# A preactivation block with a per-image depthwise convolution: its small products moved to other PSUM columns, ScalarE, VectorE and GpSimd reordered, the first image loaded in strips

**Trace summary.** One profiled execution on the slowest core, in us unless ns is written; L12 is line 12 of the kernel. 1 busy time (PEld: TensorE's weight loads), 2 busy tenths in 40 slices (PEclk: granted clock), 3 DMA queues, 4 the chain that ended last, 5 costly groups with the idle time before them and its releaser, 6 DMA issues.

```text
span 839.5 us, 25005 instructions
## 1 busy us (share of the span) xinstructions
PE 674.2 (80%) x11138; PEld 301.0 (36%) x11138; DVE 733.3 (87%) x678; ACT 582.3 (69%) x834; POOL 566.3 (67%) x421
## 2 busy tenths in 40 slices
PE   0388798888888888888898878888888888888992
PEld 0133343334333333343333333433333333333440
DVE  4759998999979998999999998889978899788853
ACT  4567786777767786777777876777766778667730
POOL 5877677677757876776768767667866667657500
PEclk9989999999989999999999999899989899888995
DMA  9926999999989999999999999889989899888555
GB/s 381 429 122 271 387 368 387 367 394 407 397 341 370 405 409 384 396 404 405 388 385 378 421 401 404 345 348 413 406 373 378 341 373 388 366 343 340 226 226 226
DMA packets 19019, 304.24 MB, mean 362 GB/s; under 512 B 2240, under 2 KB 2400, under 8 KB 2528
## 3 DMA queue, kind: packets, MB, share of 16 engines
q1 hardware_dynamic: 18912, 302.64, 89.0%
HBM read 151.64 MB, written 150.99 MB: 360 GB/s over the span
## 4 chain that ended last, share of the span: by engine, by line
DVE 41%; PE 35%; issue 8%; ACT 6%; POOL 5%; POOLq 0%; ACTq 0%
DVE x_sb L428 18%; DVE strip_max L380 16%; PE ab_ps L507 10%; PE ab_ps L495 8%; PE c_ps L520 7%; PE ab_ps L479 7%; DVE shift L400 4%; ACT fields L324 3%; ACT f_sb L313 2%; POOL pairs L239 2%; POOL pairs L233 2%; ACT squares L297 1%; DVE neg_var L403 1%; PE ab_ps L540 1%; DVE var_eps L406 1%
## 5 line engine op out<-in xcount | busy, mean ns | idle before, releaser
L233 POOL TENSOR_TENSOR pairs<-x_sb 128x1152 f32<-128x1152 f32 x128 | 336.3, 2639 | 186.6 <-ACT pairs L304 179.6
L428 DVE SCALAR_TENSOR_TENSOR x_sb<-c_ps,zbias,x_sb 128x1536 f32<-128x1536 f32 x192 | 347.0, 1807 | 68.8 <-PE c_ps L520 68.5
L297 ACT ACTIVATE squares<-x_sb,ref 128x1536 bf16<-128x1536 f32 x192 | 301.3, 1570 | 67.6 <-issue 50.1
L380 DVE TENSOR_REDUCE strip_max<-x_sb 128x3 f32<-128x1536 f32 x192 | 332.9, 1737 | 0.0
L520 PE MATMUL c_ps<-fields,tapw 32*128 32x384 f32 x1536 | 187.9, 551 | 20.6 <-DVE x_sb L428 17.0
L495 PE MATMUL ab_ps<-f_sb,stw 128*32 128x294 f32 x1536 | 125.6, 464 | 66.7 <-DVE ref L391 49.3
L479 PE MATMUL ab_ps<-x_sb,w_fold 128*32 128x480 f32 (+2 forms) x1536 | 175.9, 577 | 0.4 <-issue 0.3
L507 PE MATMUL ab_ps<-s_sb,const_sb 32*32 32x288 f32 x6144 | 156.3, 414 | 22.3 <-issue 21.8
L239 POOL TENSOR_TENSOR pairs<-pairs 128x1152 f32<-128x1152 f32 x64 | 168.9, 2639 | 5.0
L324 ACT ACTIVATE fields<-ab_ps 128x1152 f32<-128x1152 f32 x64 | 72.4, 1132 | 112.7 <-PE ab_ps L507 112.7
L507 PEld LDWEIGHTS ab_ps<-s_sb,const_sb 32*32 32x32 f32 x6144 | 86.4, 103 | 92.1 <-issue 37.0
(11 more groups left out here) (40 smaller groups left out, 215.8 us busy)
## 6 DMA issues: line engine op xcount, KB each, us to landing
x_sb<-x_in SPq DMA_DIRECT2D x64, 2304.0 KB, 14.8
x_out<-x_sb SPq DMA_DIRECT2D x64, 2304.0 KB, 8.9
const_sb<-const_in SPq DMA_DIRECT2D x1, 545.0 KB, 8.8
w_sb<-w_in SPq DMA_DIRECT2D x1, 64.0 KB, 8.3
vec_sb<-vec_in SPq DMA_DIRECT2D x1, 2.5 KB, 8.6
wf_sb<-wf_in SPq DMA_DIRECT2D x1, 16.0 KB, 7.9
```

Of the source, the lines that this page charges most:

```text
L233: nc.gpsimd.tensor_tensor(pairs[:, j * q:(j + 1) * q], x[:, j * q:(j + 1) * q], x[:, (j + 2) * q:(j + 3) * q], ALU.add).then_inc(pairs_rea ...
L297: nc.scalar.activation(squares[k % 2][:], strip(h, j), ACT.Square, bias=ref[:, m % NX:m % NX + 1], scale=-1.0, accum_out=stats[:, m % 2, 6 ...
L380: nc.vector.tensor_reduce(strip_max[:, p, :], blocks, AX.XY, ALU.max).then_inc(maxed, 1)
L428: nc.vector.scalar_tensor_tensor(part, c_ps[:, :, 0:GPIX], zbias[:], part, ALU.add, ALU.add).then_inc(c_added, 1)
```

**Old kernel.**

| | before |
|---|---|
| median of 3 runs | 838.29 us |
| the profiled execution, its own time | 841.3 us |
| span of its trace | 839.5 us |
| busy: VectorE / TensorE / ScalarE / GpSimd | 733.3 / 674.2 / 582.3 / 566.3 us |
| mean granted TensorE clock | 0.941 of full speed |
| HBM read and written | 151.64 and 150.99 MB, 360 GB/s over the span |

**Reference program.**

```python
def _L0_conv_ref(x, w1, b1, wk, bk, b_adap, w_fuse, b_fuse):   # x: 32 x 128 x 96 x 96, Cm = 32, K = 3
    f = jax.nn.relu(_conv1x1(x, w1, b1))                        # 128 -> 32 channels
    pooled = x.reshape(N, C, K, H // K, K, W // K).max(axis=(3, 5))
    g = jax.nn.relu(_conv1x1(pooled, w1, b1))                   # nine numbers per image and channel
    W_dyn = wk[None, None, :, None, None] * g[:, :, None, :, :] + bk[None, None, :, None, None]
    y = lax.conv_general_dilated(f.reshape(1, N * Cm, H, W), W_dyn.reshape(N * Cm, Cm, K, K), ...,
                                 feature_group_count=N).reshape(N, Cm, H, W) + b_adap[None, :, None, None]
    return _conv1x1(y, w_fuse, b_fuse)                          # 32 -> 128 channels

out = x + _L0_conv_ref(_gn(x), ...)   # _gn: 32 groups of 4 channels, mean and variance over group and image
```

**Modification.**

- The small products move from `ab_ps[:, 3]` to columns of `c_ps` that `conv_c` (columns 0 to 383) leaves free. TensorE waits for the additions of the groups before it ahead of each, and VectorE reads them between the wait for a `conv_c` group and its addition.
- Of the variance chain VectorE keeps the first reduction; difference, square, variance and epsilon go to GpSimd, ten steps there instead of six.
- GpSimd adds the quarters in a running sum (`sums`, two buffers), with the weights' chain after the first of three additions; ScalarE's sum of `sums` moves from the end of a step to the front of the next, ahead of `take_f`.
- Squares are taken in two pieces of a half instead of three.
- The first image is loaded in six strips, each with its own semaphore; the weights are loaded from ScalarE's queue; the last half is stored in three groups.

```diff
+SQUARES = 2
+QPIX = HPIX // SQUARES
+SUMPIX = HPIX // 4
+AHEAD = 3
+EARLY = 4
...
-        gate_ps = ab_ps[:, 3, 0:TAPS + 1]
-        stat_ps = ab_ps[:, 3, 0:12]
-        ref_ps = ab_ps[:, 3, 16:17]
-        zb_ps = ab_ps[:, 3, 20:21]
-        tapw_ps = ab_ps[:, 3, 128:128 + P]
+        gate_ps = c_ps[:, 3, 400:400 + TAPS + 1]
+        stat_ps = c_ps[:, 3, 416:424]
+        ref_ps = c_ps[:, 3, 428:429]
+        zb_ps = c_ps[:, 3, 432:433]
+        tapw_ps = c_ps[:, 0, 384:384 + P]
...
+            def here(eng, h, first, last):
+                if h < HALVES:
+                    for j in range(first // 16, (last + 15) // 16):
+                        eng.wait_ge(x_first[3 * h + j], 16)
+                else:
+                    eng.wait_ge(x_loaded[h % SLOTS], loads(h))
...
         def _(sp):
-            load(0)
-            sp.dma_start(const_sb[:], const_d).then_inc(w_loaded, 16)
...
-            for h in range(1, SLOTS):
+            for h in range(HALVES):
+                for j in range(3):
+                    sp.dma_start(strip(h, j), dram(x_d, h)[:, j * SPIX:(j + 1) * SPIX]
+                                 ).then_inc(x_first[3 * h + j], 16)
+            for h in range(HALVES, SLOTS):
                 load(h)
-            for h in range(STEPS):
+            for h in range(STEPS - 1):
                 store(h)
                 if 1 <= h and h - 1 + SLOTS < STEPS:
                     load(h - 1 + SLOTS)
...
+            for g in range(GROUPS):
+                store_group(STEPS - 1, g)
...
         def _(pool):
+            def sum_quarter(h, j):
+                if j == 1:
+                    here(pool, h, 0, 2 * CROWS)
+                    wait(pool, totalled, h - 1)
+                else:
+                    pool.wait_ge(summed, sums_before(h) + j - 1)
+                to = sums[h % 2][:, 0:SUMPIX]
+                nc.gpsimd.tensor_tensor(to, quarter(h, 0) if j == 1 else to, quarter(h, j), ALU.add
+                                        ).then_inc(summed, 1)
...
             def fold_weights(m):
-                pool.wait_ge(var_ready, m + 1)
+                pool.wait_ge(mean_ready, m + 1)
...
+                then(nc.gpsimd.tensor_tensor(shift, mean, ref[:, m % NX:m % NX + 1], ALU.subtract), m, 1)
+                then(nc.gpsimd.tensor_tensor(shift2, shift, shift, ALU.mult), m, 2)
+                then(nc.gpsimd.tensor_tensor(var, square_mean, shift2, ALU.subtract), m, 3)
+                then(nc.gpsimd.tensor_tensor(v, var, eps, ALU.add), m, 4)
...
+            for t in range(1, STEPS):
                 n, k = t // HALVES, t % HALVES
+                ahead = t + AHEAD < STEPS
+                if ahead:
+                    sum_quarter(t + AHEAD, 1)
+                if k == 1 and n + 1 < N:
+                    fold_weights(n + 1)
+                if ahead:
+                    sum_quarter(t + AHEAD, 2)
+                    sum_quarter(t + AHEAD, 3)
...
         def _(act):
+            nc.scalar.dma_start(const_sb[:], const_d).then_inc(w_loaded, 16)
...
+            for h in range(HALVES):
+                square(h, 0)
+                square(h, 1)
+                total(h)
+            square(2, 0)
+            square(2, 1)
             act.wait_ge(f_zeroed, 1)
+            for t in range(STEPS):
+                if 1 <= t and t + AHEAD - 1 < STEPS:
+                    total(t + AHEAD - 1)
+                take_f(t)
+                if t + AHEAD < STEPS:
+                    square(t + AHEAD, 0)
+                take_st(t)
                 if t == 0:
+                    total(2)
+                if t + AHEAD < STEPS:
+                    square(t + AHEAD, 1)
+                take_fields(t)
...
         def _(dve):
             def take_stats(m):
                 dve.wait_ge(stat_summed, m + 1)
+                nc.vector.tensor_reduce(pooled[:, m % 2, TAPS:TAPS + 2],
+                                        stat_ps.rearrange("p (s k) -> p s k", s=2), AX.X, ALU.add
                                         ).then_inc(mean_ready, 1)
-                nc.vector.tensor_tensor(shift[:], mean, ref[:, m % NX:m % NX + 1], ALU.subtract
-                                        ).then_inc(shift_ready, 1)
...
+            for t in range(STEPS + 1):
                 n, k = t // HALVES, t % HALVES
+                ahead, c = t + AHEAD < STEPS, t >= 1
+                product(t - 1, 0)
+                if k == 1 and n + 1 < N:
                     take_stats(n + 1)
                 if c:
                     add(t - 1, 0)
+                if ahead:
+                    strip_maximum(t + AHEAD, 0)
+                product(t - 1, 1)
+                if k == 0 and n + 2 < N:
+                    take_ref(n + 2)
                 if c:
                     add(t - 1, 1)
+                if ahead:
+                    strip_maximum(t + AHEAD, 1)
+                product(t - 1, 2)
+                if k == 1 and n + 1 < N:
+                    take_gates(n + 1)
+                if k == 0 and n < N:
+                    take_tapw(n)
                 if c:
                     add(t - 1, 2)
+                if ahead:
+                    strip_maximum(t + AHEAD, 2)
...
         def _(pe):
             def project(t):
                 pe.wait_ge(f_ready, NA * (t + 1))
-                if k == 0:
-                    pe.wait_ge(tapsel_ready, n + 1)
-                elif n < N - 1:
-                    pe.wait_ge(var_ready, n + 2)
...
+            for t in range(STEPS + 1):
                 n, k = t // HALVES, t % HALVES
+                ab, c = t < STEPS, t >= 1
+                if ab:
+                    for u in range(NA):
+                        conv_a(t, u)
+
+                wait(pe, c_added, GROUPS * (t - 1))
+                if k == 0 and n < N:
+                    pe.wait_ge(tapsel_ready, n + 1)
+                if k == 1 and n + 1 < N:
+                    sum_stats(n + 1)
+                if c:
+                    conv_c(t - 1, 0)
+                if ab:
+                    project(t)
+
+                wait(pe, c_added, GROUPS * (t - 1) + 1)
+                if k == 1 and n + 1 < N:
+                    pe.wait_ge(mean_ready, n + 2)
+                if k == 0 and n + 2 < N:
+                    sum_ref(n + 2)
+                if c:
+                    conv_c(t - 1, 1)
+                if ab:
+                    spread(t)
+
+                wait(pe, c_added, GROUPS * (t - 1) + 2)
+                if k == 0 and n + 2 < N:
+                    pe.wait_ge(ref_ready, n + 3)
+                if k == 1 and n + 1 < N:
+                    sum_gates(n + 1)
+                if k == 0 and n < N:
                     sum_tapw(n)
                 if c:
                     conv_c(t - 1, 2)
```

More of the change, by code:

```diff
@@ L21 @@
 HPIX = PIX // HALVES
+HROWS = HGT // HALVES
 SLOTS = NX * HALVES
@@ L48 @@
 AVG4, AVGP, SEL, SELT, MASKS, MASKT, KILLW, ONES, MISC = 0, 128, 256, 640, 768, 864, 960, 992, 1088
[L49 to L61, removed]
+NCONST = 1091
 def conv_kernel(nc, x_d, w1_d, vec_d, wf_d, const_d, out_d):
@@ L79, in conv_kernel @@
         fields = [sb(f"fields{i}", [P, CPIX]) for i in range(2)]
-        z_sb = sb("z_sb", [P, CHUNKS, GPIX])
-        squares = [sb(f"squares{i}", [P, SPIX], bf16) for i in range(2)]
-        pairs = sb("pairs", [P, HPIX // 2])
+        squares = sb("squares", [P, QPIX], bf16)
+        sums = [sb(f"sums{i}", [P, 2 * SUMPIX]) for i in range(2)]
         tapw = sb("tapw", [P, P])
@@ L100, in conv_kernel @@
         one_half_more = const_sb[:, MISC + 1:MISC + 2]
+        eps = const_sb[:, MISC + 2:MISC + 3]
         vec_sb = sb("vec_sb", [P, 5])
@@ L131, in conv_kernel @@
         zb_ready = sem("zb_ready")
+        x_first = [sem(f"x_first{i}") for i in range(STRIPS)]
         x_loaded = [sem(f"x_loaded{i}") for i in range(SLOTS)]
         x_stored = [sem(f"x_stored{i}") for i in range(SLOTS)]
-        pairs_ready = sem("pairs_ready")
-        pairs_folded = sem("pairs_folded")
+        summed = sem("summed")
         squared = sem("squared")
@@ L185, in group, with stored @@
             return half(h).rearrange("p (q w) -> p q w", q=CHUNKS)[:, :, g * GPIX:(g + 1) * GPIX]
[L187 to L196, removed]
+        def stored(h):
+            return 16 * (h // SLOTS + 1)
         block = ctx.enter_context(nc.Block())
@@ L221, in _, with quarter, sums_before @@
                     load(h - 1 + SLOTS)
-            for h in range(STEPS - SLOTS, STEPS):
-                sp.wait_ge(x_stored[h % SLOTS], loads(h))
+            for g in range(GROUPS):
+                store_group(STEPS - 1, g)
+            for h in range(STEPS - SLOTS, STEPS - 1):
+                sp.wait_ge(x_stored[h % SLOTS], stored(h))
+            sp.wait_ge(x_stored[(STEPS - 1) % SLOTS], stored(STEPS - 1) + 16 * (GROUPS - 1))
         @block.gpsimd
         def _(pool):
+            def quarter(h, j):
+                return half(h)[:, j * SUMPIX:(j + 1) * SUMPIX]
             def pair(h, j):
```

(177 more changed lines are left out.)

83 lines of the change are left out of this document (20 added, 63 removed).

**Predicted.** VectorE was taken to set the pace before the change, and DMA to bind first after it. First `conv_a` at 25 us, 60 steps of 11.5 us (690), four of 10.3 (41) and a tail of 14 gave 770 us, range 742 to 805.

**After the run.** Change in run time: -3.7%.

| | before | after |
|---|---|---|
| median | 836.36 us (4 runs, 833.38 to 841.97) | 804.51 us (4 runs, 803.64 to 811.36) |
| profiled execution / its span | 841.3 / 839.5 us | 803.64 / 801.8 us |
| busy: VectorE / TensorE / ScalarE / GpSimd | 733.3 / 674.2 / 582.3 / 566.3 us | 684.6 / 651.1 / 571.8 / 580.0 us |
| an image in the middle (from its first addition to the next image's, mean of images 2 to 29) | 24.71 us | 23.59 us |

The ratio is 0.963, 95% interval 0.9553 to 0.9706: faster by 3.7%, where the prediction had about 8%. Ratios compare the faster runs of each kernel, so they need not be the quotient of the medians. The first addition starts 2.0 us earlier than before (52.4 against 54.4 us), the way from the first addition to the last is 32.3 us shorter, and the time behind the last one 3.4 us shorter.

The account below looks back on a forecast made before the run.

Parts of the forecast that it names:

- VectorE sets the pace: Long middle: additions, maxima and variance chain on VectorE set the pace; freeing the chain saves some 110 us if nothing else binds.
- DMA will bind first: Middle after the change: full queues at about 406 GB/s need 11.6 us a step, against VectorE's 10.7.
- Prefetched halves can be used up: Middle: three steps of prefetch let the steps average about 11.1 to 11.5 us.
- the 11.5 us a step: Middle: the step time taken for 60 steps, 690 us of the forecast.
- Where the granted clock falls to 0.91: Stretch of 600 to 700 us: TensorE held the steps to 12.7 us, and its work stays.
- Start: Start: strips, another weights' queue and no far half's sum ahead bring the first `project` near 28 us, 13 us less.
- The split last store: End of the kernel: storing the last half in groups gives 2 us.
- The other side: Odd steps: ScalarE's sum waits 4 us for GpSimd, image 25.5 us, kernel 855 us; slower by over 1%: 0.03.
- the likeliest case: Whole kernel: the forecast of 770 us, with steps of 11.5 us; faster by over 1%: 0.93.

**Why the prediction was right in direction and twice too large in size.**

**The main cause of the gain.** It is the second buffer of GpSimd's sums. Before, GpSimd could not begin a half until ScalarE had summed the one before, and it waited 179.6 us for that. So an addition of GpSimd ran just when VectorE came to its variance chain, and the chain's first operation ended with that addition in 30 of 32 images, after 1155 ns in the mean (see the last section); `project` waited 49.3 us for the chain's end. The second buffer alone, in the kernel before, brought the operation to 160 ns and that wait to 21.7 us, and gave 807.9 against 841.0 us. The variance steps alone gave 833.9 us, ratio 0.991: with `project` free of VectorE, ScalarE's sum of GpSimd's additions, which stands ahead of the ReLU in the kernel before too (last in a step is first before the next), waited 56.8 us for GpSimd instead of 6.7. With buffer and steps together this wait was 28.3 us, and the kernel took 787.8 us, ratio 0.932. The other parts (running sum, squares in two pieces, strips) show no gain beyond the scatter of these runs but for some 5 us at the two ends. How the gain divides between the waits is not shown, and the changed kernel with a single buffer was not run. The prediction did not name the buffer at all, although that wait of 179.6 us stands in the first line of the page's costliest groups.

**The main cause that the gain is small.** The moved small products, with the new order of TensorE and VectorE around them, took some 28 us back. With the small products put back in the old bank, and TensorE and VectorE in the old order, the changed kernel took 776.8 us, ratio 0.927, against 804.5 us, ratio 0.963. How much of this is the columns and how much the order was not tried apart. The traces show the order at work in two places, which were not put back one by one either:

- The mean is taken later. In one image of the new order it took 13.5 us from the ReLU behind ScalarE's sum to the next mean (298.90 to 312.39), in one of the old order 11.4 us (306.15 to 317.57). Most of the difference is the low clock, with `project` at 3.07 against 1.69 us: where it took 1.69 us in the new order too, the way was 11.9 us (560.87 to 572.77). This way is part of a ring through GpSimd, ScalarE, TensorE and VectorE. With half of the stores left out, the ring took 22.1 us an image where `project` ran at full clock, and 23.7 where it did not.
- The reference pixel is read one step earlier, so TensorE waits in order for a load that lands 15 to 17 us after its issue.

With ScalarE's sum moved out of the loop the kernel took 802.7 us, with half of the stores left out 798.4, with both 733.4: two limits at nearly the same pace, so that curing one shows little. With the sum moved and the reference taken from the image before it took 778.8 us: 24 us for the early read, and what is left is DMA's rate, at a share of 1.00.

**Step by step.**

- *VectorE sets the pace, and its variance chain costs 1.5 us of work and 2 us of idle time an image.* This step failed. The work was sized rightly (VectorE's busy time fell from 733.3 to 683.6 us), and `project` did wait for the chain; but moved to GpSimd alone in the kernel before, the chain was worth 0.9%, and put back into the changed kernel it cost nothing (797.7 us). VectorE's freed time became idle time ahead of the additions, 68.8 to 106.7 us, as `project` now waited 51.6 us for the ReLU instead of 17.2: VectorE did not set the pace. Nor was 1155 ns the price of the first operation.
- *DMA will bind first, at about 406 GB/s or 11.6 us a step.* The rate was about right: with the sum moved and the reference taken from the image before, a share of 1.00 carried 408 GB/s and a step took 11.6 us (23.2 an image). It is no fixed figure: with the old bank and order a full share carried 413 to 425 GB/s. In the changed kernel it did not bind alone.
- *Prefetched halves can be used up, so steps average 11.1 to 11.5 us.* This happened in that same run (eight images at 21.2 to 21.9 us before the pace fell to 23.2). In the changed kernel nothing ran fast enough to use them: 60 steps took 707.2 us, 11.8 each. The ring and the early read set them, and neither was in the sum: of all its terms, the 11.5 us a step was off by the most.
- *Where the granted clock falls to 0.91, TensorE holds the steps at 12.7 us.* In the kernel after, the same stretch (600 to 700 us) had a clock of 0.97 and moved 396 GB/s, 11.9 us a step.
- *Start: `project` near 28 us instead of 41.4.* It ran at 39.3. The weights still landed at 11.5 us, ScalarE's first square waited for `ref` until 15.4 us, and four squares and two sums of 2.1 to 2.2 us in a row ended at 29.0, where I had counted no ScalarE work. The first `conv_a` came at 34.1 us, not 25.
- *The split last store gives 2 us.* The end behind the last addition became 3.4 us shorter.
- *The other side: ScalarE's sum, ahead of the ReLU, waits for GpSimd, 855 us if by 4 us in each odd step.* The mechanism was there, in the even steps: 81.5 us in 30 waits of at most 2.8 us. I gave it no weight in the likeliest case, and so took 11.5 us a step; the kernel before lost a like time to another wait (`project`, 49.3 us for VectorE), so it made the gain smaller instead of the kernel slower.

In the span of the trace the sum is off by 31.8 us: 9.1 at the start (the first `conv_a` at 34.1 for 25), 17.2 in the 60 steps (707.2 for 690, counted from addition to addition), and 5.5 in the rest (60.5 for 55), of which 18 us pass between the first `conv_a` and its addition. The measured 804.5 us lies inside the range, 742 to 805 us, by its last half microsecond; that is the width of the range and no merit of the sum.

**What to carry to other kernels.**

When engines wait for each other in a ring, follow the chain of waits once around, from an operation to the same operation an image later: where nothing slower holds it, its length is the pace, and taking work off one engine helps only if that work is on the ring. Look first at single buffers between two engines, here 179.6 us of one line's idle time, and when small operations are moved for the sake of a bank, write down for each what it now waits for and who stands behind it in order. If undoing one limit changes nothing, undo two together before dropping either.

**What the runs showed of the hardware.**

VectorE's subtraction of two 128x1 operands in SBUF was booked with 1155 ns in the mean in the kernel before, and with 160 ns once GpSimd had the second buffer, in the same place and form. In the kernel before it ended within 0.02 us of the end of an addition of GpSimd in 30 of 32 images, as here (timeline: start us, us, what; 418.63 and 418.65):

```profile
416.01 2.62 POOL L233 TENSOR_TENSOR pairs<-x_sb 128x1152 f32<-128x1152 f32 x1 [2.29 <-ACT pairs L304]
...
417.63 1.02 DVE L400 TENSOR_TENSOR shift<-pooled,ref 128x1 f32<-128x1 f32 x1
```

```profile
L402 DVE TENSOR_TENSOR shift<-pooled,ref 128x1 f32<-128x1 f32 x32 | 5.1, 160 | 1.1
```

(The second is VectorE's group in the kernel before with the second buffer alone.) The Trainium skill, "SBUF — State Buffer", "SBUF: two separate sides", states that a VectorE instruction with two inputs in SBUF contends with a GpSimd instruction that reads SBUF, and that the loser is blocked altogether; the traces agree, and show that such a wait is booked as busy time. So the second buffer also took most of the variance chain's price away: GpSimd was idle, waiting for the variance, when VectorE came to it.
